# Attention weights turned on VectorE instead of TensorE, and weight chunks split in place

## The chip, the cores and the metric

The kernel runs on the 8 cores of one Trainium2 chip. Each core computes 128 of the 1024 rows of the batch and holds no state that another core needs. The time is the device time of the slowest core, in microseconds. PE is TensorE, DVE is VectorE, ACT is ScalarE, POOL is GpSimd, and SP issues the transfers.

## What is computed

The reference is a recommender tower around a complex-valued attention layer. Cut to what matters here:

```python
sr = enc(er_W1, er_b1, er_g1, er_be1, er_W2, er_b2)     # two encoders: h @ W2.T of gelu(layernorm(x @ W1.T))
si = enc(ei_W1, ei_b1, ei_g1, ei_be1, ei_W2, ei_b2)     # each gives N = 4 states of D = 512 a row
qr = heads(sr @ Wq_r.T + bq_r)                          # likewise qi, kr, ki, vr, vi: 8 heads of 64
ar = einsum('bhnd,bhmd->bhnm', qr, kr) + einsum('bhnd,bhmd->bhnm', qi, ki)
ai = einsum('bhnd,bhmd->bhnm', qi, kr) - einsum('bhnd,bhmd->bhnm', qr, ki)
mag = sqrt(ar ** 2 + ai ** 2 + 1e-08) * HD ** (-0.5)
w = softmax(mag, axis=-1)                               # 4 x 4 weights for each row and head
out_r = einsum('bhnm,bhmd->bhnd', w, vr)                # out_i likewise
attn_r = out_r @ Wo_r.T + bo_r                          # then int_Wr, int_Wi, phases, measurement, three dense layers
```

## The kernel before

**Weights.** All weights come as 177 chunks of 128x1024 floats (512 KB), in the order of `STREAM`: 128 chunks of the two encoders, V and Q/K of four head pairs (128 to 139), three chunks of the top layer (`TOPX_A`, 140 to 142), `WO` (143 to 146), `INT` (147 to 162), and a rest. SP loads them in order. A chunk of a split layer becomes two parts: ACT rounds it to a high part (`highs`, line 465), DVE subtracts to get the low part (`lows`, through line 132), and PE makes three products for each one (`mm3`, lines 125 to 127). The four chunks 147 to 150 (`EARLY_SPLIT`) get their low part from POOL. Raw chunks, high parts and low parts have rings of their own: behind the encoders 6 raw slots and 5 slots for each part. A raw slot is free again when the low part has been made, or, for a chunk that isn't split (`PLAIN`), when PE has used it.

**Order.** Nothing is scheduled by a planner. Each engine runs its instructions in the order in which its block is written, with semaphores between the engines. `highs(c)` and `lows(c)` stand at chosen places and catch up to chunk `c`; `AHEAD_LATER` says how many chunks ahead of PE they stand in the attention part. An instruction that waits holds up all that stands behind it on its engine.

**Attention.** Heads are done in four pairs, j = 0 to 3 (`PAIRS`). PE makes Q and K of pair j from the real and then from the imaginary states (`queries_keys(j, 0)` and `(j, 1)`), with the scores of the pair before in between (`scores`, line 1194: 32 rows by 64 columns for each group of eight batch rows). The scores of eight rows against each other stand in a 32x64 block, of which only the entries of a row with itself count. For each pair:

- `magnitudes(j)`, DVE: mask, sum, square, add; then `root(j)` on ACT, `less_top(j)` on DVE, `exponential(j)` on ACT
- `weights(j)`, DVE: sum, reciprocal, and the product `wts` (line 856), which is written four times over
- `spread(j)`, POOL (line 446): `wts` times a mask gives `wbd`, 8 block-diagonal matrices of 128x128
- `turn_weights(j)`, PE (line 1134): 8 transposes into two banks; `weights_out(j)`, ACT (line 557): two copies into `wt`
- `attend(j)`, PE (line 1213): `wt` against the values; `attended_high(j)` on ACT and `attended_low(j)` on DVE (line 864) split the result into `o_hi` and `o_lo`

`keys_out(j, ri)` on ACT and `keys_swapped(j, ri)` on DVE (lines 822 and 824) bring the keys from PSUM. `scores(j)` waits for both. On DVE `keys_swapped(j, 1)` stands behind `weights(j - 1)` and `attended_low(j - 2)`.

**Behind the pairs.** PE takes chunks of `TOPX_A` (`top_x_product`, line 1227) and the first two pairs' share of five tiles of the output projection (`EARLY_WO`) while the last pairs' attention is finished, then the rest of it, then `mix(n)` with the 16 chunks of `INT`. Behind each `mix(n)` ACT and DVE make lengths, reciprocals and cosines of its result, with `highs` and `lows` of the next chunks in between.

Of the kernel before, what the change touches and what calls it, by code (L numbers as in the profile page):

```python
# [67 lines left out]
AHEAD, AHEAD_LATER = 5, 4  # L68
# [11 lines left out]
def ring(slots, more, aside=(), unsplit=()):  # L80

    def slot_of(c):
        if c in aside:
            return slots + more + c - aside[0]
        if c in unsplit:
            return -1 - c
        if c < ENCODERS:
            return c % (slots + more)
        return (c - sum(a < c for a in (*aside, *unsplit))) % slots

    slot = [slot_of(c) for c in range(CHUNKS)]
    before = [max((b for b in range(c) if slot[b] == slot[c]), default=None) for c in range(CHUNKS)]
    return slot, before, [slot[:c + 1].count(slot[c]) for c in range(CHUNKS)]


RAW_SLOT, RAW_BEFORE, RAW_USE = ring(RAW, RAW_MORE)
SPLIT_SLOT, SPLIT_BEFORE, _ = ring(SPLIT, SPLIT_MORE, EARLY_SPLIT, PLAIN)


# [35 lines left out]
def tower(nc, xT, w_all, ident_d, mask_d, vec_d, b1_d, att_b_d, rows_d, ids, tbl_0, tbl_1, tbl_2, tbl_3, y_d):  # L135
    tables = [tbl_0, tbl_1, tbl_2, tbl_3]

    with ExitStack() as ctx:
# [36 lines left out]
        mag, top, tot, wts = sb("mag", [P, QG, N]), sb("top", [P, QG]), sb("tot", [P, QG]), sb("wts", [P, QG, SUB, N])  # L175
# [20 lines left out]
        def w_raw(c):  # L196
            return slot_of(raw_ring, raw_more, RAW, RAW_SLOT[c])

        def w_hi(c):
            if c in EARLY_SPLIT:  # L200
                return hi_early[:, c - EARLY_SPLIT[0]]
            return slot_of(hi_ring, hi_more, SPLIT, SPLIT_SLOT[c])

        def w_lo(c):
            if c in EARLY_SPLIT:
                return lo_early[:, c - EARLY_SPLIT[0]]
            return slot_of(lo_ring, lo_more, SPLIT, SPLIT_SLOT[c])
# [15 lines left out]
        wbd = at("wbd", [P, QG, P], F32, room_a + 48 * KB)  # L223
        wt = at("wt", [P, QG, P], F32, room_a + 52 * KB)
# [24 lines left out]
        def weight_bank(j, side):  # L249
# [4 lines left out]
        w_in = [sem(f"w_in_{slot}") for slot in range(RAW + RAW_MORE)]  # L254
# [14 lines left out]
        sq_ready, mag_made, exp_ready, exp_made, wts_made = (  # L269
            sem("sq_ready"), sem("mag_made"), sem("exp_ready"), sem("exp_made"), sem("wts_made"))  # L270
        wbd_made, wt_made, o_hi_made, o_lo_made = sem("wbd_made"), sem("wt_made"), sem("o_hi_made"), sem("o_lo_made")
# [71 lines left out]
        def wait_turn_free(engine, i):  # L343
# [8 lines left out]
            else:  # L352
                j, what = (i - PAIR_TURNS) // 4, (i - PAIR_TURNS) % 4
                if what < 2:
                    engine.wait_ge(wt_made, 2 * j + what + 1)
                else:
                    engine.wait_ge(o_lo_made, 4 * j + what + 1)
# [13 lines left out]
        def wait_split_slot(engine, c):  # L371
# [3 lines left out]
            elif SPLIT_BEFORE[c] is not None:  # L375
                engine.wait_ge(w_used, SPLIT_BEFORE[c] + 1)
# [38 lines left out]
        def _(pool):  # L415
# [1141 lines left out]
```

## Time and profile before

| | us |
|---|---|
| median of 3 runs | 445.09 (444.32 to 445.44) |
| profiled execution | 442.89 |
| its span, slowest core (core 2) | 441.1 |
| spans of the 8 cores | 435.0 to 441.1 |
| PE / DVE / ACT / POOL busy in that span | 413.7 / 305.2 / 282.4 / 23.8 |

The span runs from the first to the last instruction of a core; 1.8 us of the profiled execution lie around it. PE is busy for 94% of it. The encoders take the first 224 us, in which the weights also keep the 16 DMA engines busy; behind them little is transferred. Starts in the rows are microseconds from the start of the span, and "[0.52 <-DVE ks]" is idle time of that engine just before the row and what ended it.

### The profile page before, as it was taken

What the parts mean: (1) busy time and instruction counts of PE and PEld (TensorE: products, weight loads), DVE (VectorE), ACT (ScalarE), POOL (GpSimd) and SP (SyncE); (2) the same over time, 40 slices, a digit from 0 to 9 for tenths busy, and PEclk for the clock granted to TensorE, in tenths of its full rate; (3) what the DMA queues carried; (4) which work ended last, traced back from release to release, by engine and by line L of the source; (5) the groups of instructions that cost most, each with busy time, mean ns of one, the idle gap of its engine ahead of it and who ended that gap; (6) DMA issues with size and microseconds to landing.
All of it is one profiled execution on the core that took longest, in us unless ns stands there. A gap on an engine that the chain in (4) does not pass through costs nothing.

```text
span 441.1 us, 5429 instructions; the slowest of 8 cores (435.0 to 441.1 us)
## 1 busy us (share of the span) xinstructions
PE 413.7 (94%) x2052; PEld 316.1 (72%) x2052; DVE 305.2 (69%) x358; ACT 282.4 (64%) x406; POOL 23.8 (5%) x22
## 2 busy tenths in 40 slices
PE   0889999699999999999999999999899999999997
PEld 0457776477787788887688878886688887985446
DVE  2478787688977999997872256557476389998021
ACT  1456675898679997666774378878987575211132
POOL 3100000000000000000000001101280000000000
PEclk9999999799999999999999999999999999999999
DMA  7999999999999999999996152002545235312440
GB/s 148 310 315 348 338 323 305 345 325 314 319 343 316 331 289 348 343 327 311 318 304 250 61 155 84 1 1 93 194 143 192 95 106 181 106 62 95 144 143 0
DMA packets 27229, 96.27 MB, mean 218 GB/s; under 512 B 3522, under 2 KB 3779, under 8 KB 27075
## 3 DMA queue, kind: packets, MB, share of 16 engines
q1 hardware_dynamic: 26354, 95.69, 66.4%
q10 hardware_dynamic: 722, 0.23, 0.3%
q8 instruction: 16, 0.26, 0.2%
q0 software_dynamic: 128, 0.01, 0.1%
q14 instruction: 9, 0.07, 0.1%
HBM read 95.92 MB, written 0.00 MB: 217 GB/s over the span
## 4 chain that ended last, share of the span: by engine, by line
PE 52%; DMA 19%; DVE 12%; ACT 10%; issue 5%; SPq 2%; POOL 0%; ACTq 0%
DMA raw_more<-w_all 13%; PE bank L125 12%; PE bank L127 12%; PE bank L126 12%; DVE lo_ring L132 6%; DMA raw_ring<-w_all 6%; PE bank L1306 3%; ACT hi_ring L465 3%; PE bank L1324 2%; PE bank L1227 2%; PE bank L1134 2%; SPq L392 2%; DVE lo_more L132 2%; PE bank L1213 1%; PE bank L1316 1%
## 5 line engine op out<-in xcount | busy, mean ns | idle before, releaser
L132 DVE TENSOR_TENSOR lo_ring<-raw_ring,hi_ring 128x1024 fp32r<-128x1024 f32 x84 | 102.3, 1240 | 31.7 <-ACT hi_ring L465 31.1
L465 ACT CAST hi_ring<-raw_ring 128x1024 fp32r<-128x1024 f32 x76 | 78.6, 1051 | 33.9 <-DMA raw_ring<-w_all 24.7
L132 DVE TENSOR_TENSOR lo_ring<-raw_more,hi_ring 128x1024 fp32r<-128x1024 f32 x36 | 43.0, 1221 | 5.0 <-ACT hi_ring L465 4.7
L125 PE MATMUL bank<-hi_ring,x_hi 128*128 128x512 f32 x92 | 39.2, 426 | 7.7 <-DVE lo_ring L132 7.6
L465 ACT CAST hi_ring<-raw_more 128x1024 fp32r<-128x1024 f32 x32 | 33.3, 1050 | 13.3 <-DMA raw_more<-w_all 12.5
L127 PE MATMUL bank<-hi_ring,x_lo 128*128 128x512 f32 x92 | 37.9, 412 | 0.0
L126 PE MATMUL bank<-lo_ring,x_hi 128*128 128x512 f32 x92 | 37.8, 411 | 0.0
L125 PE MATMUL bank<-hi_ring,h_hi 128*128 128x512 f32 x92 | 37.1, 404 | 0.3
L127 PE MATMUL bank<-hi_ring,h_lo 128*128 128x512 f32 x92 | 36.5, 396 | 0.0
L126 PE MATMUL bank<-lo_ring,h_hi 128*128 128x512 f32 x92 | 36.3, 395 | 0.0
L125 PEld LDWEIGHTS bank<-hi_ring,x_hi 128*128 128x128 f32 x92 | 18.0, 196 | 20.6 <-DVE lo_ring L132 10.0
L132 DVE TENSOR_TENSOR lo_more<-raw_ring,hi_more 128x1024 fp32r<-128x1024 f32 x22 | 26.5, 1221 | 2.1 <-ACT hi_more L465 1.9
L125 PE MATMUL bank<-s_hi,hi_ring 128*128 128x512 f32 x64 | 25.9, 405 | 0.0
L127 PE MATMUL bank<-s_hi,lo_ring 128*128 128x512 f32 x64 | 25.4, 396 | 0.0
L126 PE MATMUL bank<-s_lo,hi_ring 128*128 128x512 f32 x64 | 25.3, 396 | 0.0
L465 ACT CAST hi_more<-raw_ring 128x1024 fp32r<-128x1024 f32 x20 | 20.7, 1050 | 5.2 <-DMA raw_ring<-w_all 5.2
L446 POOL TENSOR_TENSOR wbd<-mask,wts 128x1024 f32<-128x1024 f32 x4 | 7.9, 1977 | 298.1 <-DVE wts L856 298.1
L125 PE MATMUL bank<-hi_ring,a_hi 128*128 128x512 f32 (+1 forms) x64 | 21.8, 340 | 0.9 <-DVE lo_ring L132 0.8
L127 PE MATMUL bank<-hi_ring,a_lo 128*128 128x512 f32 (+1 forms) x64 | 21.8, 340 | 0.0
L126 PE MATMUL bank<-lo_ring,a_hi 128*128 128x512 f32 (+1 forms) x64 | 21.6, 338 | 0.0
L127 PEld LDWEIGHTS bank<-hi_ring,x_lo 128*128 128x128 f32 x92 | 18.1, 197 | 4.4
L125 PEld LDWEIGHTS bank<-hi_ring,h_hi 128*128 128x128 f32 x92 | 17.3, 188 | 5.3 <-DVE lo_ring L132 1.6
(189 smaller groups left out, 869.9 us busy)
## 6 DMA issues: line engine op xcount, KB each, us to landing
raw_ring<-w_all SPq DMA_DIRECT2D x127, 512.0 KB, 8.7
raw_more<-w_all SPq DMA_DIRECT2D x50, 512.0 KB, 11.5
pre<-xT SPq DMA_DIRECT2D x4, 256.0 KB, 9.3
x_again<-xT SPq DMA_DIRECT2D x1, 1024.0 KB, 11.5
rows<-rows_given SPq DMA_DIRECT2D x1, 768.0 KB, 4.2
mask<-mask_given ACTq DMA_DIRECT2D x1, 68.0 KB
ident<-ident_given ACTq DMA_DIRECT2D x1, 64.0 KB, 9.5
strength<-tbl,idx POOLq DMA_INDIRECT x4
```

The source lines that it names most:

```text
L125: nc.tensor.matmul(out, s_hi, m_hi, start=start, stop=False, skip_group_check=shared_bank)
L126: nc.tensor.matmul(out, s_hi, m_lo, start=False, stop=False, skip_group_check=shared_bank)
L127: return nc.tensor.matmul(out, s_lo, m_hi, start=False, stop=stop, skip_group_check=shared_bank)
L132: return engine.tensor_tensor(lo, full, hi.bitcast(F32), ALU.subtract)
L392: sp.dma_start(w_raw(c), w_all[c]).then_inc(w_in[RAW_SLOT[c]], 16)
L446: nc.gpsimd.tensor_tensor(wbd[:].rearrange("p q (x b) -> p q x b", b=GB), mask_group.unsqueeze(1).broadcast_to([P, QG, SUB * N, GB]), wts[ ...
L465: nc.scalar.copy(w_hi(c), w_raw(c)).then_inc(w_hi_act, 1)
L1134: tr = nc.tensor.transpose(turn_bank(i)[:, t * P:(t + 1) * P], of[:, t * P:(t + 1) * P], ident[:])
L1213: mm = nc.tensor.matmul(turn_bank(i)[:].rearrange("p (n g b) -> p g n b", n=N, g=SG)[:, SUB * g:SUB * (g + 1)], v[:, g, 2 * j + h].rearran ...
L1227: mm = nc.tensor.matmul(mm_bank("TOP", half)[:], x_again[:, k], w_raw(TOPX[q])[:, kc * D:(kc + 1) * D], start=k == parts[0] * KC, stop=k = ...
L1306: mm = nc.tensor.matmul(mm_bank(name, 0)[:], st[:, part, dt], w_raw(c)[:, kc * D:(kc + 1) * D], start=not w and dt == 0, stop=bool(w) and ...
L1324: mm = nc.tensor.matmul(weight_bank(j, side), diag[:, d], factor[:, p, SIDES[side]], start=False, stop=p == in_bank[-1], skip_group_check= ...
```

## The change

Two things are changed.

**The turning of the weights.** `weights(j)` writes `wts` once and multiplies it on DVE by the 8-column mask into `spread`, a matrix of 32 by 32 for each head and group. Four VectorE transposes of 32x256 (32 partitions each) write the blocks of `spread`, turned, onto the diagonal of `wt`, which has two halves for even and odd pairs and was cleared once by POOL. `spread(j)` on POOL, `turn_weights(j)` on PE and `weights_out(j)` on ACT are gone.

**Chunks behind the encoders.** Their low part overwrites the raw chunk. There are nine cells for it (`WIDE`): the 6 raw slots and 3 of the 5 low slots. High parts have nine as well: the 5 high slots, the other 2 low slots, and 2 in the room of `x_lo`. A load now waits until PE has used the chunk that stood in its cell. `AHEAD_LATER` goes from 4 to 6, and the places of `highs` and `lows` around the mixes move up. On PE the second of the three `TOPX_A` products now stands behind `scores(3)`.

```diff
-AHEAD, AHEAD_LATER = 5, 4
+AHEAD, AHEAD_LATER = 5, 6
...
+WIDE = 9
+RAW_TOOK = WIDE - RAW
...
+WIDE_RAW = [("raw", slot) for slot in RAW_ORDER] + [("lo", slot) for slot in TAKEN]
+WIDE_HI = [("x", i) for i in range(2)] + [("hi", slot) for slot in TOOK_ORDER] + [("lo", slot) for slot in LEFT]
...
+def lo_cell(c):
+
+    if c < ENCODERS:
+        return "lo", c % (SPLIT + SPLIT_MORE)
+    if c in PLAIN or c in EARLY_SPLIT:
+        return None
+    return raw_cell(c)
...
             def load(c):
                 before = RAW_BEFORE[c]
-                if before in PLAIN:
+                if before is not None and raw_cell(c) in (lo_cell(before), raw_cell(before) if before in PLAIN else None):
                     sp.wait_ge(w_used, before + 1)
                 elif before is not None:
                     wait_low(sp, before)
...
+            pool.wait_ge(turned, PAIR_TURNS)
+            nc.gpsimd.memset(wt[:], 0.0).then_inc(wt_cleared, 1)
             lows(CHUNKS)
...
-                if j >= 2:
-                    weights_out(j - 2)
                 highs(FIRST[f"QK{j}_I"] + AHEAD_LATER)
...
-            highs(FIRST["INT"] + 9)
+            highs(FIRST["INT"] + 11)
             for m in range(N - 1):
                 mixed_out(m)
-                highs(FIRST["INT"] + 4 * m + 10)
+                highs(FIRST["INT"] + (13, 15, 16)[m])
                 length(m)
-                highs(FIRST["INT"] + min(4 * m + 13, 16))
+                highs(FIRST["INT"] + (13, 16, 16)[m])
...
                 step(nc.vector.reciprocal(tot[:], tot[:]))
-                if j:
-                    dve.wait_ge(wbd_made, j)
-                nc.vector.tensor_tensor(wts[:], mag[:].unsqueeze(2).broadcast_to([P, QG, SUB, N]),
-                                        tot[:].unsqueeze(2).unsqueeze(3).broadcast_to([P, QG, SUB, N]), ALU.mult).then_inc(wts_made, 1)
+                step(nc.vector.tensor_tensor(wts[:], mag[:], tot[:].unsqueeze(2).broadcast_to([P, QG, N]), ALU.mult))
+                step(nc.vector.tensor_tensor(spread[:].rearrange("p q m b -> p (q m) b"),
+                                             mask[:].unsqueeze(1).broadcast_to([P, QG * N, GB]),
+                                             wts[:].rearrange("p q m -> p (q m)").unsqueeze(2).broadcast_to([P, QG * N, GB]),
+                                             ALU.mult))
...
+                for s in range(SUB):
+                    rows = slice(s * COLS, (s + 1) * COLS)
+                    nc.vector.transpose(wt[rows, j % 2, :, s], spread[rows].rearrange("p q m b -> p q (m b)")).then_inc(wt_made, 1)
...
-            lows(FIRST["INT"] + 8)
+            lows(FIRST["INT"] + 11)
             for m in range(N - 1):
                 length2(m, m)
-                lows(FIRST["INT"] + 4 * m + 10)
+                lows(FIRST["INT"] + (13, 15, 16)[m])
...
                 scores(j - 1)
-                if j >= 2:
-                    turn_weights(j - 2)
                 queries_keys(j, 1, [0])
...
-            top_x_product(range(2), 0)
-            turn_weights(PAIRS - 2)
+            top_x_product(range(1), 0)
             scores(PAIRS - 1)
+            top_x_product(range(1, 2), 0)
             attend(PAIRS - 2)
             top_x_product(range(2, 3), 0)
 
             for ri, dt in EARLY_WO:
                 project(ri, dt, range(2))
-            turn_weights(PAIRS - 1)
             for ri, dt in EARLY_WO[:2]:
```

The first place is DVE in the turn j = 3 of the loop over the pairs, from `less_top(2)` to `keys_swapped(3, 1)`; the low part in the second row is that of chunk 143 before and of chunk 145 in the change. Before:

```order
L847 TENSOR_TENSOR mag<-mag,top 128x32 [waits dve_step]
L132 TENSOR_TENSOR lo_ring<-raw_ring,hi_ring 128x1024 [waits w_hi_act]
L852 TENSOR_REDUCE tot<-mag 128x8 [waits exp_made]
L853 RECIPROCAL tot<-tot 128x8 [waits dve_step]
L856 TENSOR_TENSOR wts<-mag,tot 128x128 [waits wbd_made,dve_step]
L864 SCALAR_TENSOR_TENSOR o_lo<-bank,att_b,o_hi 64x512 [waits o_hi_made] x4
L822 TENSOR_SCALAR ks<-bank,att_b 64x512 [waits scored,k_made]
```

The same place in the change:

```order
L879 TENSOR_TENSOR mag<-mag,top 128x32 [waits dve_step]
L178 TENSOR_TENSOR lo_in_lo<-raw_in_lo,hi_ring 128x1024 [waits w_hi_act]
L884 TENSOR_REDUCE tot<-mag 128x8 [waits exp_made]
L885 RECIPROCAL tot<-tot 128x8 [waits dve_step]
L886 TENSOR_TENSOR wts<-mag,tot 128x32 [waits dve_step]
L887 TENSOR_TENSOR spread<-mask,wts 128x256 [waits dve_step]
L897 STREAM_TRANSPOSE wt<-spread 32x8x32 [waits turned,dve_step]
L897 STREAM_TRANSPOSE wt<-spread 32x8x32 x3
L904 SCALAR_TENSOR_TENSOR o_lo<-bank,att_b,o_hi 64x512 [waits o_hi_made] x4
L854 TENSOR_SCALAR ks<-bank,att_b 64x512 [waits scored,k_made]
```

Five instructions are new between the sum of the weights and `o_lo`, and the swapped keys stand behind them. In the turn j = 2 the change has the same rows with the low part of chunk 143, where before no low part stood there.

The second place is PE from the first `TOPX_A` product to the first product of `EARLY_WO`. Before:

```order
L1227 MATMUL bank<-raw_ring,x_again 128x512 [waits w_in_2,k_swapped,x_again_in]
L1227 MATMUL bank<-raw_ring,x_again 128x512 [waits w_in_3]
L1134 MATMUL bank<-ident,wbd 128x128 [waits wt_made,wbd_made]
L1134 MATMUL bank<-ident,wbd 128x128 [waits o_lo_made]
L1194 MATMUL bank<-ks,qs 32x64 [waits k_swapped,masked_made,k_made,q_made]
L1213 MATMUL bank<-wt,v 128x4x4x8 [waits o_lo_made,wt_made]
L1227 MATMUL bank<-raw_ring,x_again 128x512 [waits w_in_4]
L125 MATMUL bank<-o_hi,hi_ring 128x512 [waits o_lo_made,w_lo_dve,q_made]
```

In the change (rows that only repeat are left out in both):

```order
L1260 MATMUL bank<-raw_ring,x_again 128x512 [waits w_in_3,k_swapped,x_again_in]
L1234 MATMUL bank<-ks,qs 32x64 [waits k_swapped,masked_made,k_made,q_made]
L1260 MATMUL bank<-raw_ring,x_again 128x512 [waits w_in_4]
L1246 MATMUL bank<-wt,v 128x4x4x8 [waits o_lo_made,wt_made]
L1260 MATMUL bank<-raw_ring,x_again 128x512 [waits w_in_5]
L171 MATMUL bank<-o_hi,hi_ring 128x512 [waits o_lo_made,w_lo_dve,q_made]
```

Ahead of the scores of pair 3 (line 1194 before, 1234 now) there is now one product of `TOPX_A` where there were two and eight transposes.

## Rows read from the trace of the kernel before

**Rows 1.** The page: span, and the transfers of chunks with their median time to landing

```profile
span 441.1 us, 5429 instructions; the slowest of 8 cores (435.0 to 441.1 us)
...
raw_ring<-w_all SPq DMA_DIRECT2D x127, 512.0 KB, 8.7
```

**Rows 2.** Timeline of PE, pairs 2 and 3: start, duration, instruction, idle time before

```profile
292.01 1.10 PE L1194 MATMUL bank<-ks,qs 128*32 128x64 f32 x64
293.04 1.09 PE L1134 MATMUL bank<-ident,wbd 128*128 128x128 f32 x8
293.89 0.48 PE L125 MATMUL bank<-s_hi,hi_ring 128*128 128x512 f32 x1
...
301.37 3.60 PE L1227 MATMUL bank<-raw_ring,x_again 128*128 128x512 f32 x8
...
306.36 1.10 PE L1194 MATMUL bank<-ks,qs 128*32 128x64 f32 x64 [0.52 <-DVE ks L822]
307.39 2.05 PE L1213 MATMUL bank<-wt,v 128*128 128x128 f32 x16
...
319.33 1.09 PE L1134 MATMUL bank<-ident,wbd 128*128 128x128 f32 x8 [1.11 <-POOL wbd L446]
...
321.65 1.95 PE L1213 MATMUL bank<-wt,v 128*128 128x128 f32 x16
```

**Rows 3.** Timeline of DVE over the same stretch

```profile
281.81 0.19 DVE L847 TENSOR_TENSOR mag<-mag,top 128x32 f32<-128x32 f32 x1
...
296.88 0.19 DVE L847 TENSOR_TENSOR mag<-mag,top 128x32 f32<-128x32 f32 x1
298.95 1.23 DVE L132 TENSOR_TENSOR lo_ring<-raw_ring,hi_ring 128x1024 fp32r<-128x1024 f32 x1 [1.88 <-ACT hi_ring L465]
...
301.07 3.09 DVE L864 SCALAR_TENSOR_TENSOR o_lo<-bank,att_b,o_hi 64x512 fp32r<-64x512 f32 x4 [0.22 <-ACT o_hi L566]
304.59 1.51 DVE L822 TENSOR_SCALAR ks<-bank,att_b 64x512 f32<-64x512 f32 x2 [0.43 <-ACT ks L538]
...
316.47 0.18 DVE L852 TENSOR_REDUCE tot<-mag 128x8 f32<-128x32 f32 x1
...
316.93 0.29 DVE L856 TENSOR_TENSOR wts<-mag,tot 128x128 f32<-128x128 f32 x1
```

**Rows 4.** Timeline of ACT over the same stretch

```profile
293.74 1.07 ACT L557 COPY wt<-bank 128x512 f32<-128x512 f32 x2 [0.23 <-PE bank L1134]
...
297.76 0.23 ACT L549 ACTIVATE mag<-mag 128x32 f32<-128x32 f32 x1
...
309.48 2.10 ACT L566 ACTIVATE o_hi<-bank,att_b 64x512 fp32r<-64x512 f32 x3 [0.21 <-PE bank L1213]
311.60 0.59 ACT L698 COPY top_x<-bank 128x512 f32<-128x512 f32 x1
...
313.28 1.28 ACT L545 ACT_TABLE_LOAD   x1
```

**Rows 5.** Timeline of POOL, the last of its four block-diagonal products

```profile
317.30 1.97 POOL L446 TENSOR_TENSOR wbd<-mask,wts 128x1024 f32<-128x1024 f32 x1 [14.40 <-DVE wts L856]
```

**Rows 6.** Timeline of DVE, later: operations whose price is used

```profile
328.51 2.73 DVE L871 SCALAR_TENSOR_TENSOR a_lo<-bank,att_b,a_hi 128x512 fp32r<-128x512 f32 x4 [1.84 <-ACT a_hi L571]
...
387.83 0.42 DVE L880 TENSOR_TENSOR unit<-unit 128x256 f32<-128x256 f32 x1
...
389.03 1.74 DVE L884 RECIPROCAL inv<-inv 128x256 f32<-128x256 f32 x1
```

**Rows 7.** Timeline of PE, its longest idle time behind the start

```profile
85.34 0.79 PE L125 MATMUL bank<-hi_ring,x_hi 128*128 128x512 f32 x1 [4.23 <-DVE lo_ring L132]
```

**Rows 8.** Windows behind that, cores 2 then 5; after five busy times the granted clock

```profile
85.00:90.00 5.00, 4.66 (x15) 3.65 (x15) 4.96 (x6) 3.26 (x5) 0.00 (x0) 0.50 0.98 333
...
84.00:94.00 10.00, 10.00 (x26) 6.76 (x27) 8.07 (x9) 8.44 (x17) 0.00 (x0) 0.54 0.99 336
```

**Rows 9.** Timeline of PE, last mix: where it waits for a low part

```profile
374.98 0.36 PE L125 MATMUL bank<-hi_ring,a_hi 128*128 128x256 f32 x1 [0.80 <-DVE lo_ring L132]
```

More of the change, by code:

```diff
@@ L77 @@
 EARLY_SPLIT = range(FIRST["INT"], FIRST["INT"] + 4)
[L80 to L93, printed above, removed]
@@ new lines, with raw_cell, hi_cell @@
+WIDE_RAW = [("raw", slot) for slot in RAW_ORDER] + [("lo", slot) for slot in TAKEN]
+WIDE_HI = [("x", i) for i in range(2)] + [("hi", slot) for slot in TOOK_ORDER] + [("lo", slot) for slot in LEFT]
+def raw_cell(c):
+    if c < ENCODERS:
+        return "raw", c % (RAW + RAW_MORE)
+    return WIDE_RAW[(c - ENCODERS) % WIDE]
+def hi_cell(c):
+    if c < ENCODERS:
+        return "hi", c % (SPLIT + SPLIT_MORE)
+    if c in PLAIN or c in EARLY_SPLIT:
+        return None
+    return WIDE_HI[(c - ENCODERS - sum(ENCODERS <= a < c for a in (*PLAIN, *EARLY_SPLIT))) % WIDE]
@@ new lines, in lo_cell, with user_before, landing_slot @@
+def lo_cell(c):
+    if c < ENCODERS:
+        return "lo", c % (SPLIT + SPLIT_MORE)
+    if c in PLAIN or c in EARLY_SPLIT:
+        return None
+    return raw_cell(c)
+def user_before(cell, c):
+    return max((b for b in range(c) if cell in (raw_cell(b), hi_cell(b), lo_cell(b))), default=None)
+RAW_BEFORE = [user_before(raw_cell(c), c) for c in range(CHUNKS)]
+HI_BEFORE = [user_before(hi_cell(c), c) if hi_cell(c) else None for c in range(CHUNKS)]
+def landing_slot(c):
+    kind, slot = raw_cell(c)
+    return slot if kind == "raw" else RAW + RAW_MORE + TAKEN.index(slot)
@@ L100, in vector_rounds @@
+RAW_SLOT = [landing_slot(c) for c in range(CHUNKS)]
+RAW_USE = [RAW_SLOT[:c + 1].count(RAW_SLOT[c]) for c in range(CHUNKS)]
 def vector_rounds(c):
@@ L206, in w_lo @@
                 return lo_early[:, c - EARLY_SPLIT[0]]
-            return slot_of(lo_ring, lo_more, SPLIT, SPLIT_SLOT[c])
+            kind, slot = lo_cell(c)
+            if c < ENCODERS:
+                return slot_of(lo_ring, lo_more, SPLIT, slot)
+            return lo_in_raw[:, slot] if kind == "raw" else lo_in_lo[:, slot]
         pre = at("pre", [P, K], F32, room_a)
@@ L352, in wait_turn_free @@
             else:
[L353 to L357, printed above, removed]
+                j, h = (i - PAIR_TURNS) // 2, (i - PAIR_TURNS) % 2
+                engine.wait_ge(o_lo_made, 4 * j + 2 + h + 1)
         def wait_low(engine, c):
@@ L549, in exponential @@
                 nc.scalar.activation(mag[:], mag[:], ACT.Exp).then_inc(exp_made, 1)
-            def weights_out(j):
-                for half in range(2):
-                    i = PAIR_TURNS + 4 * j + half
-                    act.wait_ge(turned, i + 1)
-                    if j and half == 0:
-                        act.wait_ge(turned, PAIR_TURNS + 4 * j)
-                    nc.scalar.copy(wt[:, 4 * half:4 * half + 4].rearrange("p q c -> p (q c)"), turn_bank(i)[:]
-                                   ).then_inc(wt_made, 1)
             def attended_high(j):
@@ L1196, in scores @@
                 mm.then_inc(scored, 1)
-            def turn_weights(j):
-                pe.wait_ge(wbd_made, j + 1)
-                for half in range(2):
-                    i = PAIR_TURNS + 4 * j + half
-                    wait_turn_free(pe, i)
-                    transposes(i, wbd[:, 4 * half:4 * half + 4].rearrange("p q c -> p (q c)"))
             def attend(j):
-                pe.wait_ge(wt_made, 2 * j + 2)
+                pe.wait_ge(wt_made, SUB * (j + 1))
                 if j == 0:
@@ L1209, in attend @@
                 for h in range(2):
[L1210 removed]
+                    i = PAIR_TURNS + 2 * j + h
                     wait_turn_free(pe, i)
```

82 lines of the change are left out of this document (43 added, 39 removed).

## The prediction

> **What bounds the kernel now.** I read the page first (the span, 441.1 us, is that of core 2 [rows 1]), then the timeline of PE for its idle times, then the timelines of DVE, ACT and POOL around each of them. Behind the encoders PE is nearly always at work. In the attention part it stands idle twice: 0.52 us ahead of the scores of pair 3, where it waits for the swapped keys from DVE, and 1.11 us ahead of the last transposes of weights, where it waits for POOL [rows 2]. Later it stands idle for 0.80 us in the last mix, for a low part [rows 9]. No row of PE behind the encoders waits for a transfer. So a piece of work taken from PE is a gain, as long as what PE waits for comes earlier by as much. The reader is to see in rows 2 to 4 that this doesn't hold of itself: one chain, scores, DVE, ACT, DVE, scores, goes round once for each pair in about 15 us (292.01 to 306.36), and DVE ends it last.
>
> **What is removed.** Four times eight transposes on PE. One time is 293.89 - 293.04 = 0.85 us [rows 2], together 3.4 us, and with them the wait of 1.11 us for POOL's product of 1.97 us [rows 5]. ACT loses four times two copies, 1.07 us for the two [rows 4]. POOL loses four products and gets one clearing of `wt`, which stands ahead of all pairs, where POOL has nothing else to do (it was idle for 14.40 us ahead of its last product alone [rows 5]): no cost.
>
> **What DVE gets.** Today sum, reciprocal and `wts` take 316.93 + 0.29 - 316.47 = 0.75 us [rows 3]. In their place come: sum and reciprocal, 0.46; `wts` with 32 instead of 128 columns, as the other 128x32 product 0.19 [rows 3], with the step to the next 0.23; `spread`, 128x256 in one pass, 0.42 [rows 6], with its step 0.46; four transposes of 32x256. No row shows a transpose on DVE. The bounds: 0.18, the row of the smallest operation, 128x8 [rows 3], and 1.74, the slowest row of 256 columns, a reciprocal [rows 6]. It moves one element after another like the product of 256 columns, and the width in partitions doesn't matter (64x512 and 128x512 cost the same per element in rows 3 and 6), so I take 0.42.
>
> The pitch of such instructions: four `o_lo`, which alternate between the lower and the upper half of the partitions, take 3.09 us, 0.77 each [rows 3]; four `a_lo` of as many columns, all on 128 partitions, take 2.73, 0.68 each [rows 6]. I take the larger, with no overlap, since each transpose goes to other partitions than the one before: 0.46, four of them 1.85. The Trainium skill has a rule for this ("VectorE: DVE Perf Modes", section "Two Vector instructions with no wait between them"): an instruction that starts in another group of 32 partitions than the last one is held until that has finished. The rows agree, 0.09 us apart; without the rule the four would take 1.5 us, and attention would end about 1.1 us sooner than in the sum below.
>
> So `weights(j)` grows from 0.75 to 0.46 + 0.23 + 0.46 + 1.85 = 3.0 us; with the bounds of the transpose (0.21 and 1.77 with the step) to 2.0 and 8.2.
>
> **Where that lands, pair by pair.** On DVE four `o_lo` (3.1 us) and two `ks` (1.5 us) stand behind the weights, and then PE needs 0.26 us to start (304.59 + 1.51 to 306.36) [rows 2, 3].
>
> Scores 2. `less_top(1)` ends at 282.00 [rows 3], as today; the exponential follows at 282.04. In the change the rounding of chunk 143 and its low part now stand here. From an exponential to the start of such a low part it is 298.95 - 297.76 = 1.19 us [rows 3, 4]: 283.2. The low part takes 1.2, the weights 3.0, `o_lo` 3.1, `ks` 1.5: 292.0, and the scores start at 292.3. PE, rid of one turn, could start at 292.01 - 0.85 = 291.2. It waits 1.1 us, and the 0.85 us are spent again.
>
> Scores 3. All is 0.3 late: `less_top(2)` ends at 296.88 + 0.19 + 0.3 = 297.4, the low part (now of chunk 145) starts at 298.6, weights at 299.8, `o_lo` at 302.8, `ks` at 305.9 to 307.4, scores at 307.7. ACT isn't last here: its keys of pair 3 come just ahead of 304.59 today [rows 3] and not later now, since the copies of 293.74 are gone [rows 4]. PE has come to its first `TOPX_A` product at 292.3 + (301.37 - 292.01 - 0.85) = 300.8, and with only one of the two left ahead of the scores (half of 3.60 us [rows 2]) it is done at 302.6. It stands idle for **5.1 us**, where the second product and a turn covered it before.
>
> Attend 3. The scores take 307.39 - 306.36 = 1.03 us, then the second `TOPX_A` product 1.8: `attend(2)` at 310.5. Its `o_hi` on ACT end 309.48 + 2.10 - 307.39 = 4.2 us later [rows 2, 4], 314.7; the copy of `top_x` 0.6, 315.3; from the table load behind it to the sum on DVE it is 316.47 - 313.28 = 3.2 [rows 3, 4], 318.5, now without the rounding that stood between; weights 3.0, 321.5. Only then come the `o_lo` of pair 2, of which PE needs two: 1.55 + 0.26, 323.3. PE is there 318.22 - 307.39 = 10.8 us after the start of `attend(2)` (318.22 is 319.33 less the wait), at 321.3, and waits 2.0 us. Six products, 321.65 - 319.33 - 0.85 = 1.5 us, and `attend(3)` starts at 324.8 instead of 321.65: **3.1 us late**. What follows hangs on it as today.
>
> **The chunks.** In the mixes the low parts are made earlier, in time in which DVE is idle, so the 0.80 us [rows 9] should go. A load now waits for PE's use instead of the low part. A chunk takes 8.7 us to land [rows 1]; nine cells are nine chunks ahead, against 6 raw and 5 split before. The tightest are those behind `WO`, whose last products come just ahead of the mixes: two whole mixes stand between that and the use. I cost it at nothing; if that cover were gone, PE would wait for up to a landing, 8.7 us.
>
> **The clock.** The one long idle time that the trace has behind the start is 4.23 us [rows 7]. Behind it the granted clock is 0.50 of full speed, 1.2 instead of 2.4 GHz, in the whole of 85 to 90 us on core 2, and 0.54 on the mean of 84 to 94 us on core 5 [rows 8], with PE at work. What PE did before was nothing, for 4.23 us; ahead of scores 3 it would do nothing for longer. At half speed 5 us give 2.5 us of work: scores, `TOPX_A` and `attend(2)` are all on the chain. From core 5 the bound is 5 us (10 us at half speed); the other bound is 0, if the clock stays.
>
> **Sum**, on the profiled execution's own 442.89 us: + 3.1 - 0.8 + 2.5 = + 4.8, 447.7. That execution was 2.2 us below the median of the three runs; on the median, 445.09, the forecast is 449.9.
>
> **Rivals.**
> 1. The waits come, but the clock stays or is back at once: + 2.3, 447.4. For it: in the encoders PE had been waiting for data already, here it comes from solid work. Against it: rows 7 and 8.
> 2. Transposes as short as the smallest DVE row: weights 2.0. Each us of weights is counted twice up to scores 3 and three times up to `attend(3)`, so this is 3.0 less: + 0.1 - 0.8 = - 0.7 without loss of clock, 444.4; PE would still be idle for 4.1 us ahead of scores 3, and with the clock's 2.5 it is 446.9. The Trainium skill speaks for short ones (same page, section "The three transpose paths": on VectorE 311 ns for 128x128 of 2 bytes). By that figure, an estimate, the weights would take 2.5 us and attention end 1.4 us sooner; no row here shows it.
> 3. Faster: DVE's new work doesn't show, weights as short as today's 0.75. Then scores 2 start at 291.2, the exponential of pair 2 comes 1.5 us sooner than today and ACT's keys with it, at 303.1, so `ks` and the start make it 304.9 for scores 3, `attend(2)` starts at 307.7, `o_hi` end at 311.9, the copy at 312.5, the sum comes at 315.7, the weights at 316.5 and two `o_lo` at 318.3; PE is there at 318.5 and starts `attend(3)` at 320.0: - 1.65 - 0.8 = - 2.5, 442.6, if the clock stays. It decides from about 0.15 us for a transpose, which is below every DVE row that I saw.
> 4. Transposes at the reciprocal's rate: weights 8.2, 15.6 us more up to `attend(3)`: 465. Nothing but the bound speaks for it.
>
> **How the numbers follow.** The forecast (waits and clock) 0.50, rival 1 0.16, rival 2 0.15 (0.11 with its clock unharmed), rival 3 0.14, rival 4 0.05. 0.3%, 1.34 us, is about what a measurement can tell from no change. Faster is rival 3, 0.14. The same is rival 2 with its clock, 0.11, and the part of rival 1 whose waits come out a us shorter, 0.05: 0.16. Slower is the rest, 0.70. The range reaches from rival 2, 444.4, to the sum with core 5's clock, 445.09 + 2.3 + 5 = 452.4, with half the spread of the three runs, 0.5, on both sides: 443.9 to 452.9. It leaves out rivals 3 and 4.
>
> **What would show it.** Right: in the changed timeline PE is idle for about 5 us ahead of the scores of pair 3, ended by `ks` of DVE, and about 1 us ahead of those of pair 2; the granted clock is 0.50 for some us behind the former; weights from sum to last transpose take 3 us; the wait in the last mix is gone. Wrong: if one transpose takes under 0.2 us or over 0.6, the waits change by three times four of that difference; if scores 3 wait under 3 us, an engine has been ahead of where I put it; if a row of PE behind the encoders waits for ACT rounding a chunk that has not landed, the cells are too few.

## The result, and the profile after

The changed kernel takes **451.1 us** (median) against 445.4 us for the kernel before on the same chip; the ratio is **1.0108 [1.0072, 1.0144]**. A second measurement of both kernels gave 1.0111 [1.0084, 1.0138]. On 445.09 us that is 4.8 to 4.9 us slower. Ratios leave out runs that a disturbed die lengthened; on one chip (experiments 5 and 7, the ten products of 6, the first kernel of 8) one die had a lower clock than the other in every run, also of the kernel before, so totals from there are set against the kernel before there alone.

The page of the profiled execution (core 0 is the slowest here, so times don't line up with core 2 of [rows 1 to 5]; distances do):

```profile
span 449.6 us, 5361 instructions; the slowest of 8 cores (441.7 to 449.6 us)
PE 415.9 (93%) x2020; PEld 316.3 (70%) x2020; DVE 313.1 (70%) x378; ACT 278.3 (62%) x398; POOL 16.1 (4%) x19
```

PE's timeline on core 0, which answers to [rows 2]: start, duration, operation, and in brackets the idle time before and who ended it.

```profile
295.54 1.10 PE L1234 MATMUL bank<-ks,qs 128*32 128x64 f32 x64 [1.13 <-DVE ks L854]
304.05 1.88 PE L1260 MATMUL bank<-raw_ring,x_again 128*128 128x512 f32 x4
310.87 1.94 PE L1234 MATMUL bank<-ks,qs 128*32 128x64 f32 x64 [4.94 <-DVE ks L854]
312.74 3.49 PE L1260 MATMUL bank<-raw_ring,x_again 128*128 128x512 f32 x4
316.06 1.95 PE L1246 MATMUL bank<-wt,v 128*128 128x128 f32 x16
328.66 0.47 PE L171 MATMUL bank<-o_hi,hi_ring 128*128 128x512 f32 x1 [1.94 <-DVE o_lo L904]
330.67 3.00 PE L1246 MATMUL bank<-wt,v 128*128 128x128 f32 x16
```

Three waits, all ended by DVE: 1.13 us at scores(2), 4.94 at scores(3), 1.94 ahead of the six products of `EARLY_WO` that stand before attend(3). All eight cores have them, within 0.02 us. The wait of [rows 9] in the last mix is on no core. DVE's timeline (answers to [rows 3]) shows why:

```profile
302.97 0.18 DVE L884 TENSOR_REDUCE tot<-mag 128x8 f32<-128x32 f32 x1
303.65 0.43 DVE L887 TENSOR_TENSOR spread<-mask,wts 128x256 f32<-128x256 f32 x1
304.11 1.84 DVE L897 STREAM_TRANSPOSE wt<-spread 32x256 f32<-32x256 f32 x4
305.98 3.10 DVE L904 SCALAR_TENSOR_TENSOR o_lo<-bank,att_b,o_hi 64x512 fp32r<-64x512 f32 x4
309.11 1.51 DVE L854 TENSOR_SCALAR ks<-bank,att_b 64x512 f32<-64x512 f32 x2
325.12 1.84 DVE L897 STREAM_TRANSPOSE wt<-spread 32x256 f32<-32x256 f32 x4
326.99 3.10 DVE L904 SCALAR_TENSOR_TENSOR o_lo<-bank,att_b,o_hi 64x512 fp32r<-64x512 f32 x4
```

From 302.97 to 305.98 the weights take 3.0 us; `o_lo` and the keys that PE waits for queue behind them. And the rows of PE above show a second thing: scores(3) take 1.94 us where scores(2) take 1.10, and the second `TOPX_A` product 3.49 where the first takes 1.88. The windows of core 0 (length, busy time of the five engines, granted clock, DMA share, GB/s) say that the clock was down:

```profile
306.00:308.00 2.00, 0.00 (x0) 0.00 (x0) 1.94 (x3) 1.40 (x3) 0.00 (x0) 1.00 0.79 248
310.00:312.00 2.00, 1.13 (x44) 1.16 (x48) 0.62 (x1) 0.00 (x0) 0.00 (x0) 0.50 0.00 0
312.00:314.00 2.00, 2.00 (x34) 1.31 (x26) 1.10 (x2) 0.00 (x0) 0.00 (x0) 0.50 0.00 0
316.00:318.00 2.00, 2.00 (x18) 1.94 (x17) 0.00 (x0) 0.68 (x1) 0.00 (x0) 1.00 0.35 90
328.00:330.00 2.00, 1.34 (x5) 1.15 (x6) 1.94 (x3) 0.00 (x0) 2.00 (x2) 0.87 0.03 12
330.00:332.00 2.00, 2.00 (x10) 1.81 (x9) 1.66 (x2) 0.00 (x0) 0.61 (x1) 0.50 0.00 0
```

It is 0.50 (1.2 GHz) behind the wait of 4.94 us, and **again** at 330 us, behind the wait of 1.94.

**A ruler for what follows.** The encoders end at another moment on each core (217 to 229 us), and that hides effects of a microsecond in the total. From the first product of V to the first product of `MEAS` (the layer behind the mixes), though, a kernel whose clock doesn't fall takes the same time on all cores within 0.14 us. I call this the *stretch*. One row each (the window of core 0; PE's busy time is the first of the five): before, then after.

```profile
222.90:402.84 179.94, 176.41 (x1076) 142.99 (x1077) 117.09 (x153) 112.48 (x168) 18.36 (x8) 1.00 0.36 121
```

```profile
228.08:412.99 184.91, 175.89 (x1044) 142.08 (x1045) 124.94 (x173) 107.69 (x160) 11.28 (x5) 0.97 0.37 124
```

On core 0 the stretch grew by 5.0 us, the whole loss (over the eight cores it takes 182.6 to 185.4 us in place of 179.9 to 180.0). PE issues 32 products fewer and yet is busy nearly as long; it is idle for 9.0 us in place of 3.5.

### The profile page after: what moved, and what is told of

Read it like the earlier page. It is cut to its first block, busy times and chain, and to the rows that moved or that the text cites. A ratio compares the mean times of both kernels' runs of the same rounds, so it can differ in the third digit from the quotient of the medians.

```text
span 449.6 us, 5361 instructions; the slowest of 8 cores (441.7 to 449.6 us)
## 1 busy us (share of the span) xinstructions
PE 415.9 (93%) x2020; PEld 316.3 (70%) x2020; DVE 313.1 (70%) x378; ACT 278.3 (62%) x398; POOL 16.1 (4%) x19
## 4 chain that ended last, share of the span: by engine, by line
PE 51%; DMA 18%; DVE 17%; ACT 7%; issue 4%; SPq 2%; ACTq 0%; DVEq 0%
DMA raw_more<-w_all 16%; PE bank L171 12%; PE bank L173 12%; PE bank L172 12%; DVE lo_ring L178 7%; PE bank L1339 3%; PE bank L1260 3%; ACT hi_ring L510 2%; PE bank L1357 2%; DMA raw_ring<-w_all 2%; DVE lo_more L178 2%; SPq L449 1%; DVE o_lo L904 1%; DVE wt L897 1%; PE bank L1349 1%
## 5 line engine op out<-in xcount | busy, mean ns | idle before, releaser
L510 ACT CAST hi_ring<-raw_ring 128x1024 fp32r<-128x1024 f32 x59 | 61.2, 1053 | 26.5 <-DMA raw_ring<-w_all 23.4
L178 DVE TENSOR_TENSOR lo_ring<-raw_ring,hi_ring 128x1024 fp32r<-128x1024 f32 x56 | 67.3, 1223 | 11.3 <-ACT hi_ring L510 10.6
L1148 PE MATMUL bank<-b,ones 1*128 1x512 f32 x16 | 10.9, 764 | 11.6 <-DMA ident<-ident_given 11.6
L602 ACT ACTIVATE o_hi<-bank,att_b 64x512 fp32r<-64x512 f32 x16 | 10.9, 684 | 16.5 <-PE bank L1246 16.2
L172 PEld LDWEIGHTS bank<-lo_ring,x_hi 128*128 128x128 f32 x92 | 18.0, 196 | 3.6
L173 PEld LDWEIGHTS bank<-hi_ring,h_lo 128*128 128x128 f32 x92 | 17.3, 188 | 4.2
L172 PEld LDWEIGHTS bank<-lo_ring,h_hi 128*128 128x128 f32 x92 | 17.3, 188 | 3.8
L178 DVE TENSOR_TENSOR lo_more<-raw_more,hi_more 128x1024 fp32r<-128x1024 f32 x14 | 16.8, 1222 | 1.5 <-ACT hi_more L510 1.3
L171 PE MATMUL bank<-hi_more,x_hi 128*128 128x512 f32 x36 | 15.8, 439 | 0.3 <-DVE lo_more L178 0.3
```

The source lines that it names most:

```text
L171: nc.tensor.matmul(out, s_hi, m_hi, start=start, stop=False, skip_group_check=shared_bank)
L172: nc.tensor.matmul(out, s_hi, m_lo, start=False, stop=False, skip_group_check=shared_bank)
L173: return nc.tensor.matmul(out, s_lo, m_hi, start=False, stop=stop, skip_group_check=shared_bank)
L178: return engine.tensor_tensor(lo, full, hi.bitcast(F32), ALU.subtract)
L510: nc.scalar.copy(w_hi(c), w_raw(c)).then_inc(w_hi_act, 1)
L602: nc.scalar.activation(o_hi[to, ri, j], turn_bank(i)[ri * HD:(ri + 1) * HD], ACT.Identity, bias=b_v[ri][to, j:j + 1]).then_inc(o_hi_made, 1)
```

## The experiments

Theory A was that the loss is DVE's longer queue ahead of `ks` and `o_lo`, with the clock's fall behind it; the rivals were that the new cells cost a share, that a transposition is mispriced, and that the clock costs nothing.

**1. The turning alone** (the changed kernel with the cells, and the lookahead of four, as before):

```diff
-AHEAD, AHEAD_LATER = 5, 6
+AHEAD, AHEAD_LATER = 5, 4
...
-        lo_in_raw = at("lo_in_raw", [P, RAW, CW], F32R, raw_ring_at)
...
```

> Only the turning of the weights is changed (spread and four 32-row transposes on VectorE, no products and copies for it elsewhere, the second TOPX_A product behind scores(3)); the chunk cells and the lookahead of four stay as before. Theory A (the whole loss is the longer VectorE chain ahead of keys_swapped and of the low parts of attended): the same three waits as in the changed kernel, 1.1 us at scores(2), 4.9 us at scores(3), 1.9 us ahead of the six early products, the same fall of the granted clock behind them, and the wait of 0.8 us in the last mix as before; 451 to 452 us. Theory B (the new cells cost a share, for instance the wait of about 1 us at the first V product): that wait is as before and the time is 449 us or less. Theory C (the cells with six chunks of lookahead hide work that the turning would cost): over 453 us.

Measured: 450.4 us against 443.3 on this chip, ratio 1.0164 [1.0119, 1.0209] (452.4 on 445.09), so the turning by itself costs more than the whole change, though the two intervals overlap. But the waits aren't those that I expected of A: none at scores(2), 4.95 us at scores(3), and **2.94** in place of 1.94 us ahead of the six products. The wait in the last mix is as before, as expected. PE on core 0:

```profile
303.61 1.94 PE L1172 MATMUL bank<-ks,qs 128*32 128x64 f32 x64 [4.95 <-DVE ks L792]
322.17 0.77 PE L125 MATMUL bank<-o_hi,hi_ring 128*128 128x512 f32 x1 [2.94 <-DVE o_lo L842]
378.23 0.36 PE L125 MATMUL bank<-hi_ring,a_hi 128*128 128x256 f32 x1 [0.85 <-DVE lo_ring L132]
```

The microsecond is a rounding that with a lookahead of four stands on ACT between `top_x` and the root of pair 3; with six it is done by then:

```profile
312.62 0.59 ACT L669 COPY top_x<-bank 128x512 f32<-128x512 f32 x1
313.23 1.05 ACT L448 CAST hi_ring<-raw_ring 128x1024 fp32r<-128x1024 f32 x1
314.29 1.28 ACT L528 ACT_TABLE_LOAD   x1
```

And scores(2) wait only with six, when a low part stands ahead of the weights there.

**2. The cells alone** (the old turning on PE, ACT and POOL):

```diff
-AHEAD, AHEAD_LATER = 5, 4
+AHEAD, AHEAD_LATER = 5, 6
...
+        lo_in_raw = at("lo_in_raw", [P, RAW, CW], F32R, raw_ring_at)
...
```

> Only the nine cells, the low parts in place of raw chunks, the lookahead of six and the places of high and low parts in the mixes are changed; the weights are turned as before by GpSimd, TensorE and ScalarE. Theory A: nothing is lost, the wait of 0.8 us in the last mix is gone, 444.0 to 445.5 us, the granted clock over the pairs stays at 1.00. Theory B (the cells cost a share of the 5.7 us): 446.5 us or more, with longer waits for chunks at the first V product.

Measured: 441.3 us, ratio 0.9957 [0.9935, 0.9979], 443.2 us on 445.09 where 444.0 to 445.5 were expected. The cells are a gain, by more than A's 0.8 us; theory B has fallen. The stretch:

```profile
224.27:401.46 177.19, 175.57 (x1076) 142.91 (x1077) 117.49 (x153) 112.02 (x168) 18.34 (x8) 1.00 0.37 126
```

It is 2.75 us shorter. The wait for POOL's `wbd` (1.11 us [rows 2]) is gone with the rounding ahead of it, and so is the last mix's. That one costs more than the 0.80 us that the row shows. In the kernel before (core 0) products that elsewhere start 0.12 us apart start 1.07 us apart there, and 0.37 us apart once more in a gap that shows no idle time:

```profile
372.26 0.27 PE L127 MATMUL bank<-hi_ring,a_lo 128*128 128x256 f32 x1
373.33 0.36 PE L125 MATMUL bank<-hi_ring,a_hi 128*128 128x256 f32 x1 [0.80 <-DVE lo_ring L132]
374.00 0.28 PE L127 MATMUL bank<-hi_ring,a_lo 128*128 128x256 f32 x1
374.37 0.39 PE L125 MATMUL bank<-hi_ring,a_hi 128*128 128x256 f32 x1
```

With the products right behind both gaps, which start 0.19 and 0.22 us later, 1.4 us are lost, since these rows count a product as busy until 0.27 to 0.39 us after its start, beyond the start of the next.

**3. Both `TOPX_A` products ahead of scores(3)**, otherwise the changed kernel:

```diff
-            top_x_product(range(1), 0)
+            top_x_product(range(2), 0)
             scores(PAIRS - 1)
-            top_x_product(range(1, 2), 0)
```

> The changed kernel with the second TOPX_A product put back ahead of scores(3). The VectorE chain is untouched, so by theory A scores(3) starts at the same time behind keys_swapped, but TensorE is idle for 4.9 - 1.9 = 3.1 us there in place of 4.9 us, and what follows comes 1.9 us earlier: 449.2 us if the granted clock falls behind the 3.1 us as it did behind 4.9 us, about 447.5 us if it stays at 1.00. A rival, that the order of the products makes no difference because the weights of the last pair end the chain: 451 us and a longer wait ahead of the early products.

Measured: 444.1 us, ratio 1.0022 [1.0000, 1.0045] (446.1 on 445.09), better than either number. Behind the last wait, 1.9 us again, the clock fell on two cores alone (4 and 5). The wait at scores(3) is 3.2 us on all cores, but the clock fell behind it on five of them and stayed on three (0, 4, 6). Core 0 and core 1, the two microseconds in which their scores(3) run:

```profile
300.00:302.00 2.00, 1.78 (x70) 1.72 (x71) 0.62 (x1) 0.00 (x0) 0.00 (x0) 1.00 0.12 45
...
306.00:308.00 2.00, 2.00 (x61) 1.83 (x53) 0.41 (x1) 0.00 (x0) 0.00 (x0) 0.50 0.06 23
```

The stretch is 179.31 us on core 0 and 180.85 on core 1. One run and one wait, and 1.5 us from the clock (2.5 us on core 2, which takes 181.85 with a single fall too).

**4. Keys first.** Nothing added, nothing left out; the order alone:

```diff
                 queries_out(j, 1)
+                keys_out(j, 1)
                 if j >= 2:
                     attended_high(j - 2)
-                keys_out(j, 1)
...
                 weights(j - 1)
+                keys_swapped(j, 1)
                 if j >= 2:
                     attended_low(j - 2)
-                keys_swapped(j, 1)
...
             magnitudes(PAIRS - 1)
+            attended_low(PAIRS - 2)
             less_top(PAIRS - 1)
...
             weights(PAIRS - 1)
-            attended_low(PAIRS - 2)
...
-            top_x_product(range(1), 0)
+            top_x_product(range(2), 0)
             scores(PAIRS - 1)
-            top_x_product(range(1, 2), 0)
```

> As the kernel with both TOPX_A products ahead of scores(3), and in each pair's turn keys_swapped(j,1) stands ahead of the low parts of attended(j-2) on VectorE, the keys' copy ahead of attended's high parts on ScalarE, and attended_low(2) ahead of less_top(3) and weights(3). No operation is added or left out. Theory A (the position in VectorE's queue is the whole cost, not the work): keys_swapped(3,1) ends about 307.5 us in place of 310.6 us, the waits of 1.1, 4.9 and 1.9 us are each under 0.5 us, the granted clock stays at 1.00 from 290 to 335 us, 440 to 443 us, faster than the kernel before. Rival (VectorE is the bound of this stretch, whatever the order): the waits move to attend and to the turn banks, 446 to 450 us.

Measured: 437.4 us, ratio **0.9878 [0.9839, 0.9916]**: faster than the kernel before, and 439.7 us on 445.09, a little under the 440 to 443 us expected. The stretch on core 0, and all that is left of the waits in the pairs (the row of core 4; the others show the same within 0.01 us):

```profile
220.88:394.95 174.07, 171.92 (x1044) 139.26 (x1045) 126.12 (x173) 107.83 (x161) 12.31 (x5) 1.00 0.41 133
```

```profile
302.33 1.10 PE L1234 MATMUL bank<-ks,qs 128*32 128x64 f32 x64 [1.16 <-DVE ks L854]
```

The same 1044 products as in the changed kernel, 10.8 us sooner: idle 2.15 in place of 9.02 us, busy 171.92 in place of 175.89 us. The wait of 1.16 us is more than the 0.5 that was expected. Against experiment 2, which has the same cells and the old turning, PE is busy for 3.65 us less (175.57 - 171.92); the prediction counted 3.4 us of products removed.

**5. Each transposition twice**, on the changed kernel:

```diff
...
+                for s in range(SUB):
+                    rows = slice(s * COLS, (s + 1) * COLS)
+                    nc.vector.transpose(twice[rows, :, s], spread[rows].rearrange("p q m b -> p q (m b)"))
                 for s in range(SUB):
```

> The changed kernel with each of the four 32-row transposes made twice, the first time into a tile that nobody reads. Theory A (weights(j) is on the path three times: at scores(2), at scores(3) and ahead of the six early products, at 0.46 us for a transpose): weights grows from 3.0 to 4.8 us and each of the three waits by 1.8 us, from 1.1, 4.9 and 1.9 to 3.0, 6.8 and 3.8 us, together 5.5 us: 456 to 458 us if the granted clock falls a little longer, a ratio to the kernel before of about 1.024. Rival (a transpose is cheap and the pitch of 0.46 us is the wait of the last one): under 1 us for four more, each wait under 0.9 us longer, a ratio under 1.017.

Measured: 461.6 us against 450.2 (medians; no ratio is on record). The rows are of core 1.

```profile
287.71 1.94 PE L1238 MATMUL bank<-ks,qs 128*32 128x64 f32 x64 [2.92 <-DVE ks L855]
305.68 1.94 PE L1238 MATMUL bank<-ks,qs 128*32 128x64 f32 x64 [6.05 <-DVE ks L855]
325.74 0.76 PE L171 MATMUL bank<-o_hi,hi_ring 128*128 128x512 f32 x1 [3.71 <-DVE o_lo L908]
```

```profile
297.12 1.78 DVE L898 STREAM_TRANSPOSE twice<-spread 32x256 f32<-32x256 f32 x4
298.91 1.84 DVE L901 STREAM_TRANSPOSE wt<-spread 32x256 f32<-32x256 f32 x4
```

DVE's rows on the same core have four more transpositions at 1.78 us, and the waits grow by 1.79, 1.1 and 1.77 us. The first and the last do so on every core within 0.04 us. The middle one doesn't, it is 4.8 to 6.1 us: the clock now falls behind the wait at scores(2) too, on all cores, so that PE comes later to scores(3). On core 0, where that fall comes just behind scores(2) and leaves them their 1.10 us, scores(3) start 17.13 us behind scores(2) (312.49 - 295.36) in place of 15.33: 1.80 us more. The price of about 0.46 us for a transposition, and that the weights count at all three waits, stand.

**6. Filling the wait.** Products that nobody needs, ahead of the first `TOPX_A` product, at first ten:

```diff
+            bank_free("TOP", 0)
+            wait_chunk(pe, TOPX[0])
+            for _ in range(10):
+                nc.tensor.matmul(mm_bank("TOP", 0)[:], x_again[:, 0], w_raw(TOPX[0])[:, 0:D], start=True, stop=True)
             top_x_product(range(1), 0)
```

> The changed kernel with ten more products of the shape 128x512 fp32 of TOPX_A on TensorE (about 0.47 us each) ahead of the first TOPX_A product, in the place of the wait of 4.9 us at scores(3); their result is overwritten by the product that follows. Theory A (the idle time lowers the granted clock, and that costs time of its own behind the wait): the wait shrinks to some 0.3 us, scores(3) starts at the same time, the granted clock stays at 1.00 from 308 to 318 us, scores(3) and the second TOPX_A product take 1.1 and 1.9 us in place of 1.9 and 3.5 us, and the time falls by 2.5 to 3 us though ten products are added: a ratio of about 1.004 to the kernel before. Rival (what follows is bound by VectorE and ScalarE, which keep their pace, so the clock costs nothing): a ratio of 1.011, as without the ten products, with a longer wait ahead of the six early products.

I had read a record as a product: each product leaves two. Ten took 8.74 us. The wait was gone and scores(3) ran in 1.10 us, but they came 3.6 us later than in the changed kernel, and the ratio was 1.0161 [1.0095, 1.0226] where 1.004 was expected. With five:

```diff
-            for _ in range(10):
+            for _ in range(5):
```

> The changed kernel with five more products ahead of the first TOPX_A product in place of ten (a product of 512 fp32 columns takes 0.87 us as the run with ten shows, so five take 4.4 us of the wait of 4.9 us); their result is overwritten. Theory A (the clock has a price of its own): scores(3) starts as in the changed kernel, after a wait of about 0.6 us, at a granted clock of 1.00, and from its start to the six early products pass 15.5 us, as with ten, in place of 17.8 us: 2.3 us less than the changed kernel in the same place, a ratio to it of about 0.995. Rival (what was saved with ten products came from the later start, for which VectorE and ScalarE were ready): 17 us or more pass there and the time is that of the changed kernel.

Measured, beside the changed kernel on one chip: 447.9 us, ratio 1.0039 [1.0017, 1.0061], where the changed kernel has 451.8 us, 1.0111. **Five products more, and 3.2 us less by the ratios (4.0 by the medians).** The stretch on core 0, and its two remaining waits:

```profile
223.81:404.78 180.97, 176.29 (x1054) 141.12 (x1055) 125.14 (x173) 108.35 (x161) 11.29 (x5) 1.00 0.39 127
```

```profile
306.61 1.10 PE L1234 MATMUL bank<-ks,qs 128*32 128x64 f32 x64 [0.64 <-DVE ks L854]
322.05 0.47 PE L171 MATMUL bank<-o_hi,hi_ring 128*128 128x512 f32 x1 [1.91 <-DVE o_lo L904]
323.52 1.95 PE L1246 MATMUL bank<-wt,v 128*128 128x128 f32 x16
```

Scores(3) to the six products take 15.4 us, as expected. On core 0 no fall at all is left, and scores(3) start 82.80 us behind the first V product, as in the changed kernel (82.79). So 184.91 - 180.97 = **3.9 us** is the price of the clock in core 0's changed kernel. On cores 1, 3 and 4 the second fall came (stretch 182.5 to 182.6): 1.6 us by itself. Core 4 of the changed kernel has the first alone, 182.55, also 1.6 us; on the other seven, by difference, the first costs 2.2 to 2.8 (2.3 on core 0), if the second costs 1.6 there.

**7. The old turning with keys first** (experiment 2 with the order edits of experiment 4):

```diff
                 queries_out(j, 1)
+                keys_out(j, 1)
...
-                keys_out(j, 1)
...
                 weights(j - 1)
+                keys_swapped(j, 1)
...
-                keys_swapped(j, 1)
...
+            attended_low(PAIRS - 2)
...
             weights(PAIRS - 1)
-            attended_low(PAIRS - 2)
...
```

> The kernel that has only the new cells, with the weights still turned on GpSimd, TensorE and ScalarE, and with keys_swapped ahead of the low parts of attended, the keys' copy ahead of its high parts, and attended_low(2) ahead of less_top(3). Theory A (turning on VectorE spares TensorE the products that turn the weights, and only the order hid that gain): no wait above 0.5 us, but the products that turn the weights stay, so 440 to 441.5 us by the times of the run that had the new cells alone (441.3 us), 3 us above the kernel that has both. Rival (the gain of the new order has nothing to do with the turning): 437 to 438 us here too.

Measured: ratio 0.9971 [0.9912, 1.0029]. The rival's 437 to 438 us (0.986 to 0.988 by the 443.3 us of experiment 2's chip) are refuted, but A's waits under 0.5 us aren't there either. Keys first is no gain for the old turning: `o_lo` is late now, holds a bank, and the transposes of weights wait for it, 1.48 us on every core (core 0):

```profile
305.12 0.65 PE L1196 MATMUL bank<-ident,wbd 128*128 128x128 f32 x4 [1.48 <-DVE o_lo L926]
```

Its stretch is 178.3 us on cores 2, 3 and 6, whose granted clock is 1.00 from end to end of it: 1.1 us more than in experiment 2 and 4.2 us more than with the new turning in the same order (174.07). So the gain of experiment 4 belongs to turning and order together.

**8. What is left of the wait at scores(3).** In the kernel of experiment 4 the low part ahead of the weights is put behind the keys:

```diff
-                lows(FIRST[f"QK{j}_I"] + 1 + AHEAD_LATER)
                 weights(j - 1)
                 keys_swapped(j, 1)
+                lows(FIRST[f"QK{j}_I"] + 1 + AHEAD_LATER)
                 if j >= 2:
                     attended_low(j - 2)
```

> The kernel with keys first, and the low part of the next chunk (1.23 us on VectorE, which waits 1.23 us for ScalarE's rounding) also put behind weights(j) and keys_swapped(j,1). Theory A: weights(2) starts when the exponential ends, 2.1 us earlier, and the wait of 1.16 us that is left at scores(3) is gone; 436 to 437 us, 0.3% below the kernel with keys first. Rival: the low part comes late for the next product and TensorE waits there for 1 us or more, 437.5 us or above.

Measured: ratio 0.9881 [0.9830, 0.9931], no better than experiment 4. Neither account holds: 0.57 us stay at scores(3), and a wait of 1.08 us for a bank that `o_lo` holds appears in attend(2).

```profile
308.38 1.16 PE L1246 MATMUL bank<-wt,v 128*128 128x128 f32 x8 [1.08 <-DVE o_lo L904]
```

Then low part and rounding both behind the whole turn of the pair, and the two kernels beside it for comparison:

```diff
-                highs(FIRST[f"QK{j}_I"] + 1 + AHEAD_LATER)
                 queries_out(j, 1)
                 keys_out(j, 1)
                 if j >= 2:
                     attended_high(j - 2)
+                highs(FIRST[f"QK{j}_I"] + 1 + AHEAD_LATER)
...
                 keys_swapped(j, 1)
                 if j >= 2:
                     attended_low(j - 2)
+                lows(FIRST[f"QK{j}_I"] + 1 + AHEAD_LATER)
```

> The kernel with keys first, and the rounding and the low part of the chunk that lies far ahead put behind the whole turn of the pair on both engines (after the high parts of attended on ScalarE, after its low parts on VectorE). Theory A: weights(2) starts with the exponential's end, keys_swapped(3,1) ends ahead of the last TOPX_A product's end, the third low part of attended(1) is there before attend(2)'s second half; no wait above 0.3 us from 240 to 390 us, 0.2 to 0.4% below the kernel with keys first. Rival: as when only the low part was moved, one wait of about 1 us appears in another place, and the time is that of the kernel with keys first.

> The kernel with keys first once more, beside the others on one chip: a ratio to the kernel before of about 0.988, one wait of 1.2 us at scores(3).

> The changed kernel itself, unaltered, so that the runs beside it have its time on the same chip: a ratio to the kernel before of about 1.011, waits of 1.1, 4.9 and 1.9 us.

Measured on one chip: 0.9844 [0.9818, 0.9871] for this one, 0.9845 [0.9814, 0.9876] for keys first, 1.0111 for the changed kernel. No row of PE between the first products of V and of `MEAS` shows idle time on any core, and the stretch is 1.2 to 1.4 us shorter than with keys first beside it, on each of the eight (core 0):

```profile
222.74:395.50 172.76, 171.77 (x1044) 139.33 (x1045) 125.80 (x173) 107.87 (x160) 12.31 (x5) 1.00 0.40 130
```

The total doesn't resolve 0.3%: where the encoders end differs from run to run by more. Both are 1.6% faster than the kernel before, by the intervals 1.2 to 1.9%.

## Why the prediction was right in its sum, and where it wasn't

- **Weights on DVE**: 3.0 us predicted and measured. Four transpositions take 1.84 us, about 0.46 apart, with a mean of 436 ns for one, so none overlaps the next. The trace agrees with what the Trainium skill ("VectorE: DVE Perf Modes", section "Two Vector instructions with no wait between them") says of an instruction that starts in another group of 32 partitions. The estimate of 2.5 us for the weights, from the 311 ns that the Trainium skill gives for 128x128 of 2 bytes ("VectorE: DVE Perf Modes", section "The three transpose paths"), is too low for these 32x256 blocks of fp32: the measurement decides.
- **The three waits**: 1.1, 5.1 and 2.0 us predicted, 1.13, 4.94 and 1.94 measured. Without a fall of the clock (experiment 6, core 0) attend(3) starts 99.71 us behind the first V product (323.52 - 223.81), 97.07 us in the kernel before: 2.6 us late against 3.1 predicted. 0.3 of the difference is there at scores(3), which start 1.0 us later than in the kernel before (82.79 against 81.76 us behind the first V product), where 1.3 was predicted; the other 0.2 were not located.
- **The clock, the step that failed.** Predicted was one fall, worth 2.5 us. There are two, worth 3.9 us on core 0. The first was sized about rightly (2.3 us, and 1.6 on core 4); the second, worth 1.6 us, wasn't foreseen. The sum had the wait of 2.0 us but let only the long one lower the clock, and gave no reason: in the kernel before the falls stand behind 3.8 to 4.2 us of idle time, on all eight cores, and none behind the 1.1 us in its pairs, so its rows left 2.0 us open.
- **The cells, mis-sized the other way.** Predicted was - 0.8 us; from attend(3) to `MEAS` it is 81.26 us (404.78 - 323.52) in place of 82.87, - 1.6. 1.4 us of that are the two gaps in the last mix, which the idle time of [rows 9] understates; the other 0.2 us were not located. "No cost" for loads that wait longer holds: nothing behind V waits for a chunk.
- **The sum**: + 2.6 + 3.9 - 1.6 = + 4.9 against + 4.8. That it came out is luck: the clock's miss of 1.4 us was cancelled by 0.8 us at the cells and a half microsecond at attend(3). The range had the clock's part, with 0 to 5 us.
- **Rivals**: 1 (the clock stays) is refuted by the windows at 0.50, and experiment 6 gives the price; 2 and 4 (price of a transposition) by the 0.46 us and experiment 5; 3 (hidden) by the waits.
- The first product of V waits 0.3 to 1.4 us for a low part in the changed kernel, none to 0.8 in the kernel before; in experiment 2, which has the cells too, it is none to 0.75. Whether that is the change or the chunks' arrival at the encoders' end stays open; it lies ahead of the stretch.

## What to carry to other kernels

Work moved from a busy engine to an idle one is placed in a queue: what stands behind it there, and who waits for that, decides. The same operations were 1.1% slower than before in one order and 1.2 to 1.6% faster in another, because each pair's chain passes DVE twice. Put what the bottleneck engine waits for next ahead of what it needs later, and compare stretches between two fixed products when the total is noisier than the effect.

## What the runs showed of the hardware

- Waits of one length don't always end alike: behind 1.9 us of idle PE the clock was halved on seven and on eight of eight cores in two profiles of the changed kernel, on six with ten products in the wait before, on three with five, and on two in experiment 3; behind 2.9 us on six in experiment 1; behind 3.2 us on five of eight; behind 4.9 us on all eight.
- Useless products in a wait can pay: with 4.4 us of them the kernel took 3.2 us less than without, as the clock stayed at 2.4 GHz behind them.
- The idle time that a row shows can understate what a wait cost: 0.80 us shown, 1.0 us by the starts of the products, and 0.4 us more in a second gap that shows none.
